# Windowed cross-attention with a quantised feed-forward: VectorE's work in other slots, q opened in quarters

## The edit

In VectorE's steps: the moments of x (two steps ahead) go from slot 3 to slot 5; both turns of v go to slot 2 (from slot 7 of the step before and slot 1); the multiplies of v's first half go from slots 2 and 4 to slots 3 and 4, those of its second half from slots 5 and 0 to slots 7, 0 and 1; sums' reciprocals and pt's remainders come ahead of the residual in slots 6 and 7. ScalarE normalises x in slot 7, two steps ahead, not in slot 0, one step ahead. At the start: q is laid out in quarters and its first quarter is spread by itself; shift and mask of the 4-bit words are one instruction; the one-hot table of the groups is made by GpSimd; the four weight chunks are made in the start and in slots 0, 1 and 2 (before: the last in slot 4).

```diff
-        q_parts = sb("q_parts", [P, 2, PAIRS, 2, T // 2], F16)
+        q_parts = sb("q_parts", [P, 4, PAIRS, 2, T // 4], F16)
-        q_diag = sb("q_diag", [P, 2, PAIRS * 2 * NU // 2, H, QB], F16)
+        q_diag = sb("q_diag", [P, 4, PAIRS * 2 * NU // 4, H, QB], F16)
...
+            def quarters_of_q(some, signal):
+
+                rows = slice(some[0], some[-1] + 1)
                 for h in range(H):
-                    sp.dma_start(q_diag[h:P:H, half, :, h, :],
-                                 q_parts[h:P:H, half, :, :, :].rearrange("p q a (u t) -> p (q a u) t", t=QB)
-                                 ).then_inc(q_spread[half], 16)
+                    sp.dma_start(q_diag[h:P:H, rows, :, h, :].rearrange("p f u t -> p (f u) t"),
+                                 q_parts[h:P:H, rows, :, :, :].rearrange("p f q a (u t) -> p (f q a u) t", t=QB)
+                                 ).then_inc(signal, 16)
...
-            spread_q(Step(0, 0), 0)
+            sp.wait_ge(q_rest, 2)
+            sp.wait_ge(q_zeroed[0], 1)
+            quarters_of_q(range(0, 1), q_first)
             load_x(Step(0, 1))
+            quarters_of_q(range(1, 2), q_spread[0])
             spread_q(Step(0, 0), 1)
...
+            def hot_rows():
+
+                pool.wait_ge(groups_in, 16)
+                pool.wait_ge(part_ready, 1)
+                g, neg = g_f[0:GROUPS, :], gneg_f[0:GROUPS, :]
+                pool.tensor_copy(g, g_i[0:GROUPS, :]).then_inc(hot_ready, 1)
...
+                pool.tensor_scalar(hot_h[0:GROUPS, :], g, part_f[0:GROUPS, 0:1], None,
+                                   ALU.is_equal).then_inc(hot_ready, 1)
...
             pool.memset(zeros_of_k(0), 0.0).then_inc(k_zeroed, 1)
+            hot_rows()
             pool.memset(zeros_of_q(1), 0.0).then_inc(q_zeroed[1], 1)
...
-                    if nxt and s == (0 if done else 2):
+                    if cur and not done and s == 2:
                         norm_x(at.shift(1))
+                    if cur and s == 7 and at.k + 2 < STEPS:
+                        norm_x(at.shift(2))
...
-                in_order(dequant, dve.tensor_tensor(words[c], words[c],
-                                                    shift_i[:, 0:1].broadcast_to([P, OUT_F]),
-                                                    ALU.logical_shift_right))
-                in_order(dequant, dve.tensor_scalar(words[c], words[c], 15, None, ALU.bitwise_and))
+                in_order(dequant, dve.tensor_scalar(words[c], words[c], shift_i[:, 0:1], 15,
+                                                    ALU.logical_shift_right, ALU.bitwise_and))
...
                     if cur:
                         maxima(at, s)
-                    if cur and not done and s in (0, 1, 4):
-                        dequantise((1, 2, None, None, 3)[s])
+                    if cur and not done and s < KC - 1:
+                        dequantise(s + 1)
+                    if done and s == 1:
+                        v_diagonals(at.shift(-1), 1, range(3, NB))
                     if done2 and s == 1:
                         rest_of_x2t(at.shift(-2), 0)
                         rest_of_x2t(at.shift(-2), 1)
                     if cur and not done and s == 1:
                         moments_x(at.shift(1))
-                    if cur and s == (3 if done else 5) and at.k + 2 < STEPS:
+                    if cur and s == 5 and at.k + 2 < STEPS:
                         moments_x(at.shift(2))
-                    if cur and s == 5:
-                        v_diagonals(at, 1, range(0, 2))
-                    if nxt and s in (5, 6):
-                        rest_of_v(at.shift(1), s - 5)
+                    if nxt and s == 5:
+                        rest_of_v(at.shift(1), 0)
                     if done and s == 0:
-                        v_diagonals(at.shift(-1), 1, range(2, NB))
-                    if done and s == 1:
+                        v_diagonals(at.shift(-1), 1, range(1, 3))
+                    if done and s == 2:
+                        turn_v(at, 0)
                         turn_v(at, 1)
-                    if cur and s in (2, 4):
-                        v_diagonals(at, 0, range(s - 2, s))
+                    if cur and s in (3, 4):
+                        v_diagonals(at, 0, range(2 * s - 6, 2 * s - 4))
+                    for st, o in lagged_octet(s, SUM_LAG, cur, done, at):
+                        invert(st, o)
+                    if nxt and s == 6:
+                        rest_of_v(at.shift(1), 1)
+                    for st, q in lagged(s, REST_LAG, cur, done, at):
+                        rest_of_probs(st, q)
+                    if cur and s == 7:
+                        v_diagonals(at, 1, range(0, 1))
                     if done and s in (6, 7):
                         residual(at.shift(-1), s - 6)
                         moments_x1(at.shift(-1), s - 6)
-                    if nxt and s == 7:
-                        turn_v(at.shift(1), 0)
-                    for st, o in lagged_octet(s, SUM_LAG, cur, done, at):
-                        invert(st, o)
-                    for st, q in lagged(s, REST_LAG, cur, done, at):
-                        rest_of_probs(st, q)
...
+                if at.k == 0 and k == 0:
+                    pe.wait_ge(q_first, SPREAD)
+                elif k in (0, 4) or at.k == 0 and k == 2:
                     pe.wait_ge(q_spread[k // 4], at.before(SPREAD) + SPREAD)
```

More of the change, by code:

```diff
@@ L209, in build @@
         consts = sem("consts")
+        part_ready = sem("part_ready")
         consts_ready = sem("consts_ready")
         tables = sem("tables")
-        tables_ready = sem("tables_ready")
+        hot_ready = sem("hot_ready")
+        groups_in = sem("groups_in")
+        q_first = sem("q_first")
         dequant = sem("dequant")
@@ L272, in build @@
         last_rstd = sem("last_rstd")
-        N_FFN_LOADS = 3
+        N_FFN_LOADS = 2
         N_BIAS_LOADS = 4
@@ L312, in zeros_of_q @@
         def zeros_of_q(half):
-            return q_diag[:, half, :, :, :].rearrange("p u h t -> p (u h t)").bitcast(F32)
+            return q_diag[:, 2 * half:2 * half + 2, :, :, :].rearrange("p f u h t -> p (f u h t)").bitcast(F32)
         def zeros_of_k(par):
@@ L389, in spread_q @@
                     sp.wait_ge(scored, at.shift(-1).after(8, 4 * half + 3))
+                quarters_of_q(range(2 * half, 2 * half + 2), q_spread[half])
+            def quarters_of_q(some, signal):
+                rows = slice(some[0], some[-1] + 1)
                 for h in range(H):
-                    sp.dma_start(q_diag[h:P:H, half, :, h, :],
-                                 q_parts[h:P:H, half, :, :, :].rearrange("p q a (u t) -> p (q a u) t", t=QB)
-                                 ).then_inc(q_spread[half], 16)
+                    sp.dma_start(q_diag[h:P:H, rows, :, h, :].rearrange("p f u t -> p (f u) t"),
+                                 q_parts[h:P:H, rows, :, :, :].rearrange("p f q a (u t) -> p (f q a u) t", t=QB)
+                                 ).then_inc(signal, 16)
             def step(at, done2, done, cur, nxt):
@@ L427, in _ @@
             sp.dma_start(s_h[0:GROUPS, :], scales).then_inc(ffn_in, 16)
-            sp.dma_start(g_i[0:GROUPS, :], g_idx.unsqueeze(0).broadcast_to([GROUPS, IN_F])).then_inc(ffn_in, 16)
+            sp.dma_start(g_i[0:GROUPS, :], g_idx.unsqueeze(0).broadcast_to([GROUPS, IN_F])).then_inc(groups_in, 16)
             sp.dma_start(w_rows[:, 3, :], twice(wo)).then_inc(weights_in[3], 16)
@@ L465, in root @@
                 pool.tensor_tensor(sh[:, :], mv[:, :, 0], rs[:, :], ALU.mult).then_inc(rs_done, 1)
+            def hot_rows():
[3 more added lines that the diff above has]
+                pool.tensor_copy(g, g_i[0:GROUPS, :]).then_inc(hot_ready, 1)
+                pool.wait_ge(hot_ready, 1)
+                pool.tensor_scalar(neg, g, 0.0, float(GROUPS), ALU.is_lt, ALU.mult).then_inc(hot_ready, 1)
+                pool.wait_ge(hot_ready, 2)
+                pool.tensor_tensor(g, g, neg, ALU.add).then_inc(hot_ready, 1)
+                pool.wait_ge(hot_ready, 3)
+                pool.tensor_scalar(g, g, 0.0, float(GROUPS - 1), ALU.max, ALU.min).then_inc(hot_ready, 1)
+                pool.wait_ge(hot_ready, 4)
+                pool.tensor_scalar(hot_h[0:GROUPS, :], g, part_f[0:GROUPS, 0:1], None,
+                                   ALU.is_equal).then_inc(hot_ready, 1)
             def rest_of_q(at, pr):
                 pool.wait_ge(q_out, at.after(2, pr))
-                pool.tensor_tensor(q_parts[:, :, pr, 1, :], q32[:, :].rearrange("p (f t) -> p f t", f=2),
+                pool.tensor_tensor(q_parts[:, :, pr, 1, :], q32[:, :].rearrange("p (f t) -> p f t", f=4),
                                    q_parts[:, :, pr, 0, :], ALU.subtract).then_inc(q_rest, 1)
@@ L603, in q_taken_out @@
                 if at.k == 0:
-                    act.activation(q_parts[:, :, pr, 0, :], q_bank(at, pr).rearrange("p (f t) -> p f t", f=2),
```

(27 more changed lines are left out.)

## The computation

```python
# x, ctx: [32, 64, 512]; 8 heads of 8 channels, window 16
n = layernorm(x)                                  # over the last axis
q, k, v = Wq@n + bq, Wk@ctx + bk, Wv@ctx + bv
k, v = pad(k, (8, 7)), pad(v, (8, 7))             # each position sees 16 neighbours
idx = arange(T)[:, None] + arange(16)[None, :]
attn = softmax(einsum('bhdt,bhdtw->bhtw', q, k[..., idx]) / sqrt(8))
x = x + Wo @ einsum('bhtw,bhdtw->bhdt', attn, v[..., idx]) + bo
W = (nibbles(qweight) - nibbles(qzeros)[g_idx]) * scales[g_idx]    # 512 x 512, 4 bits
x = x + (layernorm(x) @ W as f16 + bias)
```

## Where the time went without the edit

| what | before |
|---|---|
| time, median of 3 runs | 323.52 us (323.29 to 325.37) |
| the profiled execution, time / span | 323.31 us / 321.5 us |
| TensorE matmul busy | 278.1 us, 87% |
| VectorE busy | 270.9 us, 84% |
| ScalarE busy | 209.0 us, 65% |
| GpSimd busy | 188.7 us, 59% |
| chain that ended last, by engine | TensorE 52%, VectorE 36%, waiting for nothing shown 5%, ScalarE 3%, GpSimd 2% |

### Its profile

One profiled execution on the slowest core, in us unless ns is written; L12 is line 12 of the kernel. 1 busy time (PEld: TensorE's weight loads), 2 busy tenths in 40 slices (PEclk: granted clock), 3 DMA queues, 4 the chain that ended last, 5 costly groups with the idle time before them and its releaser, 6 DMA issues.

```text
span 321.5 us, 9614 instructions
## 1 busy us (share of the span) xinstructions
PE 278.1 (87%) x3869; PEld 187.7 (58%) x3869; DVE 270.9 (84%) x500; ACT 209.0 (65%) x414; POOL 188.7 (59%) x158
## 2 busy tenths in 40 slices
PE   6738868799989997999899998999799789889874
PEld 2224436675667656665676566765666467676731
DVE  5699699997898799977998789878995899699764
ACT  4621573879396948696687839693869557646742
POOL 8700876559363895469735985389546963354110
PEclk9975798999999999999999999999999999999979
DMA  4797227613671168406770367326730645000303
GB/s 135 175 140 97 78 45 132 97 62 49 125 118 43 39 70 155 139 2 65 175 158 2 48 138 112 102 39 73 147 77 2 74 99 94 3 2 2 123 26 116
DMA packets 148421, 27.13 MB, mean 84 GB/s; under 512 B 135440, under 2 KB 139668, under 8 KB 148376
## 3 DMA queue, kind: packets, MB, share of 16 engines
q1 hardware_dynamic: 147512, 25.98, 42.4%
q10 hardware_dynamic: 864, 0.53, 0.8%
HBM read 13.91 MB, written 4.19 MB: 56 GB/s over the span
## 4 chain that ended last, share of the span: by engine, by line
PE 52%; DVE 36%; issue 5%; ACT 3%; POOL 2%; ACTq 1%; DVEq 0%; POOLq 0%
PE ps_o L1176 9%; DVE v_diag L828 9%; PE ps_s L1133 8%; PE ps_m L1208 7%; PE ps_m L1195 7%; PE ps_t L1158 5%; PE ps_m L1093 4%; PE ps_m L1101 4%; DVE pt L849 4%; DVE row_max L834 3%; DVE v_parts L817 3%; PE ps_s L1143 3%; PE ps_s L1125 2%; DVE row_sum L840 2%; DVE v_pairs L807 2%
## 5 line engine op out<-in xcount | busy, mean ns | idle before, releaser
L497 POOL TENSOR_TENSOR probs<-probs,inv_sum 128x1024 f32<-128x1024 f32 x32 | 61.2, 1913 | 57.3 <-DVE inv_sum L845 57.3
L642 ACT ACTIVATE probs<-ps_s 128x512 f32<-128x512 f32 x64 | 38.2, 598 | 57.4 <-PE ps_s L1143 56.9
L1176 PEld LDWEIGHTS ps_o<-pt,v_diag 128*128 128x128 f16 x1488 | 49.5, 98 | 41.7 <-issue 24.0
L828 DVE TENSOR_SCALAR v_diag<-v_parts,batch_of_row 128x2048 f16<-128x2048 f16 x64 | 57.8, 943 | 12.5 <-PE ps_o L1176 12.5
L1176 PE MATMUL ps_o<-pt,v_diag 128*128 128x64 f16 x1488 | 53.7, 193 | 16.3 <-DVE pt L849 11.0
L1133 PEld LDWEIGHTS ps_s<-k_diag,q_diag 128*128 128x128 f16 x1536 | 56.7, 101 | 10.0 <-issue 2.2
L1133 PE MATMUL ps_s<-k_diag,q_diag 128*128 128x64 f16 x1536 | 58.3, 197 | 0.0
L834 DVE TENSOR_REDUCE row_max<-ps_s 128x16 bf16<-128x512 f32 x64 | 43.3, 677 | 12.9 <-PE ps_s L1133 12.8
L661 ACT ACTIVATE att<-ps_o 32x256 f32<-32x256 f32 x124 | 46.0, 371 | 2.9 <-PE ps_o L1176 1.8
L491 POOL TENSOR_TENSOR half_sum<-probs 128x512 f32<-128x512 f32 x32 | 42.3, 1320 | 5.2 <-ACT probs L642 5.1
L849 DVE TENSOR_TENSOR pt<-ps_t,pt 128x512 f16<-128x512 f32 x62 | 40.2, 648 | 0.0
(11 more groups left out here) (134 smaller groups left out, 419.4 us busy)
## 6 DMA issues: line engine op xcount, KB each, us to landing
x_sb<-in_x SPq DMA_DIRECT2D x8, 512.0 KB, 3.8
c_sb<-in_ctx SPq DMA_DIRECT2D x8, 512.0 KB, 4.3
q_diag<-q_parts SPq DMA_DIRECT2D x128, 32.0 KB, 2.5
xr_sb<-in_x SPq DMA_DIRECT2D x8, 512.0 KB, 3.8
k_diag<-k_parts SPq DMA_DIRECT2D x28, 128.0 KB, 2.4
result<-x SPq DMA_DIRECT2D x14, 256.0 KB, 2.7
x<-in_L_ffn_qweight SPq DMA_DIRECT2D x4, 256.0 KB, 4.4
k_diag<-k_parts ACTq DMA_DIRECT2D x4, 128.0 KB, 4.4
```

Source lines behind the costliest of these rows:

```text
L497: pool.tensor_tensor(src, src, inv_sum[:, o % 2, :].unsqueeze(2).broadcast_to([P, CELLS, KB]), ALU.mult).then_inc(normed, 1)
L642: act.activation(bank_of_probs(k), ps_s[k % S_BANKS][:, :], ACT.Exp, scale=float(HD) ** -0.5).then_inc(exped, 1)
L828: op = dve.tensor_scalar(v_diag[:, :, blocks, :, b, :], src, batch_of_row[:, b:b + 1], None, ALU.mult)
L1176: last = pe.matmul(value_banks(at, q // 2)[:, q % 2, cell:cell + 64], v_diag[:, vp, 4 * q + j, half * HH:(half + 1) * HH, :, :] .rearrange ...
```

## Expected

The prediction took TensorE to bound the middle steps (32.35 us busy of 34.74) and VectorE the start. From 323.5 us it took 10.8 for six steps and 4 for the start: 308.7, predicted as 309 us, range 303 to 316.

## On the chip

The kernel now needs 1.5% more time.

| what | before | after |
|---|---|---|
| time, median of 4 runs each | 323.46 us (323.29 to 325.37) | 328.96 us (327.39 to 330.69) |
| ratio, 95% interval | | 1.0151 (1.0099 to 1.0203) |
| profiled execution, time / span | 323.31 / 321.5 us | 329.69 / 327.9 us |
| VectorE busy | 270.9 us, 84% | 287.5 us, 88% |
| v_diag's 64 multiplies | 57.8 us, mean 943 ns | 74.0 us, mean 1188 ns |

The account below looks back on a forecast made before the run.

Parts of the forecast that it names:

- VectorE does the same work per step; TensorE's 32.35 us is the floor.: Middle steps of 34.74 us: VectorE's work (30.13 us busy) stays the same; TensorE, busy 32.35 us, sets the limit.
- The rival way, multiplies beside GpSimd's normalising, 327 us.: VectorE's tightest slots: moved pairs take 2.33 instead of 1.40 us, adding some 2.3 us a step; slower by over 1%: 0.04.
- the forecast of 32.94: Forecast length in us of a middle step: 34.74 us before, less the 1.8 us to be gained.
- The residual and its moments go behind the remainder in slot 7.: VectorE, slot 7: residual and moments, which stood ahead, go behind the remainder TensorE wants; helps clear its 1.58 us wait.
- TensorE's waits of 1.58 us at the step's turn and 0.71 us in slot 5 would go.: TensorE's waits for remainders of turned probabilities and of v: the change clears both causes, with 0.5 us kept in slot 0.
- the 1.8 us a step of gain: Each of six steps: TensorE's waits of 2.29 us less 0.5 us kept in slot 0; 10.8 us in all.
- The start, 4 us.: Start, VectorE the chain: four dequantising instructions saved (2.8 us), group table to GpSimd, q's first quarter earlier; 4 us counted.

## Looking back

### Why the prediction was wrong

The forecast was 309 us (303 to 316), and the kernel took 328.96 us. The main cause is that VectorE's multiplies of v were moved beside GpSimd's instructions and waited until those had ended. The one that came to slot 7 took 2.34 us beside GpSimd's normalising of the probabilities. With that normalising cut to a thirty-second and the multiply left in its place, it took 0.74 us, the step fell from 35.85 to 34.31 us, and the time from 328.96 to 320.56 us.

- *"VectorE does the same work per step; TensorE's 32.35 us is the floor."* This is the step that failed: the sum carried the multiplies to their new slots at the old price and kept TensorE as the limit. The instructions are the same, their durations are not: the eight multiplies of a step took 7.2 us before, when two of them waited for GpSimd, and 9.5 us after, when four did, and VectorE's busy time rose from 30.13 to 32.61 us in a step of 35.84. With its waits in series (2.4 us for GpSimd's half sums, the first stage of the rows' sums) VectorE became the limit: it has 40% of the chain that ended last and GpSimd 17%, where TensorE had 52% and GpSimd 2%. The Trainium skill, page "SBUF — State Buffer", section "Who interferes with whom", lists the tensor-by-scalar form among those that can block against GpSimd and the reduction among those that never do; the traces agree, with multiplies of 0.74 to 2.34 us and reductions that kept their length: the rows' sums took 636 to 687 ns in the change, also beside GpSimd's instructions, and 662 to 689 before.
- *The rival way, multiplies beside GpSimd's normalising, 327 us.* The mechanism was the right one, but slower by over 1% had a chance of 4%, and it was priced per pair at 2.33 instead of 1.40 us. The pair read for that, at 146.20 us, met no normalising but GpSimd's remainder of k, 1.16 us long; a single multiply that is issued just after a normalising of 1.91 us pays 1.6 us. That its total lay within 2 us is partly luck: it counted 2.3 us a step over the forecast of 32.94, and the step came out 2.9 over. GpSimd's timeline of the kernel before already showed what was to be met: a normalising of 1.92 us started after slot 7's maxima (VectorE, 154.33 us), in the slot to which the multiply was moved:

```profile
146.15 1.16 POOL L475 TENSOR_TENSOR k_parts<-k,k_parts 128x512 f16<-128x512 f32 x1
...
154.73 1.92 POOL L497 TENSOR_TENSOR probs<-probs,inv_sum 128x1024 f32<-128x1024 f32 x1
```

- *The residual and its moments go behind the remainder in slot 7.* What this releases later was not priced at all. The moments release GpSimd's root (of the second normalisation), which stands ahead of the half sums of slot 0, for which VectorE's row sums wait. Before, a turn of v, a remainder, the maxima and two multiplies lay between moments and row sums, and there was no wait. After, only maxima and two multiplies, and VectorE waits 1.32 us. With the root put behind the half sums the step fell by 1.19 us to 34.66. With the multiply moved to slot 6 the step was 34.12 us; both edits together gave 33.96 us, not the sum of the two gains, since the half sums then met the moments and held up one of those.
- *TensorE's waits of 1.58 us at the step's turn and 0.71 us in slot 5 would go.* They went, but waits on VectorE's maxima and remainder and on ScalarE came in their place, 2.6 us in a step; the 1.8 us a step of gain became 1.11 us of loss.
- *The start, 4 us.* Too large, and lost in the change. With the old slots the new start gave 321.73 against 324.46 us, a gain of 2.7; in its traced execution the fused shift and mask of the 4-bit words took 0.71 us. In the profiled execution of the change it waited behind GpSimd's table and two zero fills and took 6.94 us, and the first maxima came 3.7 us later than before; savings in the first two steps left 2.2 us of that at the third step.

With the slots alone changed the kernel took 327.51 us, 3.05 over the kernel before, at a step of 35.86 us. So the loss in the step lies in the slots; the start, which was to give 4 us, brought the change nothing (328.96 us with both).

### What to carry to other kernels

Before VectorE's work is moved, lay GpSimd's timeline beside the new place: a multiply by a column that takes 0.74 us alone cost 1.6 us more beside a GpSimd instruction of 1.91 us, and behind GpSimd instructions without a gap one instruction of VectorE took 6.94 us. Two kernels with the same instructions can differ by which of them meet. Then follow what the moved work releases on the other engines; moments that come later may start a root that stands ahead of something the same engine needs next. Undoing one of two losses in one chain doesn't tell what undoing both will give; that has to be run.

### What was not expected of the hardware

- An instruction of VectorE that waited for GpSimd was not served when the running instruction ended. The fused shift and mask of the 4-bit words was issued at 15.80 us, during a GpSimd instruction, and ended at 22.74, after two further ones that followed without a gap (1.62, 3.50 and 1.85 us). In another run, issued 0.5 us ahead of the first of these, it took 0.71 us. With these 0.7 us of difference in the issue went 4.4 us at the first maxima (27.85 against 23.43 us). That may be why runs with the new start spread (313.98 to 321.15 us with both edits); untraced runs can't show it.
- An instruction of GpSimd that is already running can still be the one that gives way: its root over 128x2 elements took 1.21 us instead of 0.70 when two multiplies came 0.43 us behind its start, and they took no longer than alone.
- A small instruction waits too: one of 128x2 elements took 1.28 us instead of 0.17 beside GpSimd's half sums of 1.27 us.
